# Loads of rows on one queue, parameters prepared beside the normalisation, and the scan's factors copied by ScalarE

## What was changed

Every row tile is issued by SyncE. GpSimd's queue loads the gate weights first, then the parameters, then the constants; a mask constant (`msk32`) is gone. On ScalarE the exponentials of the parameters stand behind the statistics of the normalisation; on VectorE the gate's weights are copied after the third batch is applied, and the parameters are made before the last batch is applied. GpSimd writes the first exponents without waiting for the applied rows. The factors `CF` have two buffers, zeroed once, and ScalarE copies them (`carries`, 31 of each 32 elements) where VectorE multiplied by a mask. The diff, cut to its core:

```diff
@@ -107,11 +107,11 @@
         GP = [at("GP%d" % i, 41024 + 1024 * i, 1024) for i in range(4)]
         LAB = [at("LAB%d" % i, 45120 + 1024 * i, 1024) for i in range(2)]
         SEV = at("SEV", 47168, 256); STT = at("STT", 47424, 256)
-        CF = at("CF", 47680, 256)
+        CF = [at("CF%d" % i, 47680 + 256 * i, 256) for i in range(2)]
         HB = [at("HB%d" % i, 48192 + 264 * i, 264) for i in range(2)]
         YST = [at("YST%d" % i, 48720 + 512 * i, 512) for i in range(2)]
         LA = at("LA", 49744, 512); CB = at("CB", 50256, 512); A128 = at("A128", 50768, 512)
-        MK = at("MK", 51280, 128); IO = at("IO", 51408, E2S); KM = at("KM", 51544, 32)
+        MK = at("MK", 51280, 128); IO = at("IO", 51408, E2S)
         JB = at("JB", 51576, 1); FLC = at("FLC", 51584, 1)
         KE = at("KE", 51592, 128); KGB = at("KGB", 51720, NE); bcol = at("bcol", 51736, 32)
@@ -503,14 +503,6 @@
         @block.scalar
         def act_program(s):
-            for j in range(1, 2 * NT, 2):
-                s.dma_start(out=u_tile(j), in_=x_src(j)).then_inc(ld_x[batch_of(j)], 16)
-            s.wait_ge(ld_p1, 16 * 6)
-            for ten in (P1A, P1T, P2A, P2T):
-                s.activation(ten[:, :], ten[:, :], AF.Exp).then_inc(s_exp, 1)
-            s.wait_ge(v_la, 2)
-            s.activation(A128[:, :], A128[:, :], AF.Exp).then_inc(s_a128, 1)
             for k in range(len(LNB)):
                 a, e = LNB[k]
@@ -527,6 +519,11 @@
                 s.activation(STA[:, S_S + a:S_S + e], STA[:, S_T1 + a:S_T1 + e], AF.Sqrt).then_inc(s_rt, 1)
             s.wait_ge(v_q1, 1)
             s.activation(STA[:, S_Q1:S_Q1 + 16], STA[:, S_T2:S_T2 + 16], AF.Sqrt).then_inc(s_q1, 1)
+            s.wait_ge(ld_p1, 16 * 6)
+            for ten in (P2A, P2T, P1A, P1T):
+                s.activation(ten[:, :], ten[:, :], AF.Exp).then_inc(s_exp, 1)
+            s.wait_ge(v_la, 2)
+            s.activation(A128[:, :], A128[:, :], AF.Exp).then_inc(s_a128, 1)
             def decays(b):
@@ -547,10 +544,20 @@
                 s.copy(YST[b % 2][:, :], bass.AP(PY[b % 2], 0, [[1024, 128], [512, 2], [192, 2], [1, 128]])
                        ).then_inc(s_y, 1)
+            def carries(b):
+                if b >= 2:
+                    s.wait_ge(v_sc, b - 1)
+                s.copy(bass.AP(CF[b % 2], 1, [[256, 128], [32, 8], [1, 31]]),
+                       bass.AP(A128, b * 8, [[512, 128], [1, 8], [0, 31]])).then_inc(s_cf, 1)
             decays(0)
             decays(1)
+            entries(0)
+            s.wait_ge(s_a128, 1)
+            s.wait_ge(v_cf, 2)
+            carries(0)
+            carries(1)
             s.wait_ge(u_ok, 2 * NT)
-            entries(0)
             entries(1)
             decays(2)
             for b in range(NB):
@@ -565,6 +572,8 @@
                     outputs(b - 1)
                 if b + 2 < NB:
                     entries(b + 2)
+                if b > 0 and b + 1 < NB:
+                    carries(b + 1)
             outputs(NB - 1)
@@ -642,22 +651,6 @@
         @block.vector
         def dve_program(v):
             seq = Seq(v_seq)
-            v.wait_ge(ld_p1, 16 * 6)
-            v.tensor_tensor(CB[:, :], P1B[:, :], P1C[:, :], ALU.mult).then_inc(seq.up(), 1)
-            v.wait_ge(v_seq, seq.n)
-            v.wait_ge(s_exp, 2)
-            v.scalar_tensor_tensor(LA[:, :], P1A[:, :], -1.0, P1T[:, :], ALU.mult, ALU.mult).then_inc(v_la, 1)
-            v.tensor_tensor(CB[:, :], CB[:, :], P1T[:, :], ALU.mult).then_inc(seq.up(), 1)
-            v.wait_ge(v_la, 1)
-            v.tensor_scalar_mul(A128[:, :], LA[:, :], 128.0).then_inc(v_la, 1)
-            v.wait_ge(s_exp, 4)
-            v.scalar_tensor_tensor(P2A[:, :], P2A[:, :], -1.0, P2T[:, :], ALU.mult, ALU.mult).then_inc(v_la2, 1)
-            v.wait_ge(t_gw, 1)
-            v.memset(gwT[:, :], 0.0).then_inc(seq.up(), 1)
-            v.wait_ge(v_seq, seq.n)
-            v.tensor_copy(bass.AP(gwT, 0, [[256, 128], [32, 8], [1, 16]]),
-                          bass.AP(PS[2], 0, [[512, 128], [16, 8], [1, 16]])).then_inc(v_gw, 1)
             def done(ins):
                 ins.then_inc(seq.up(), 1)
@@ -691,15 +684,38 @@
                     v.scalar_tensor_tensor(u_tile(j), u_tile(j), STA[:, S_S + j:S_S + j + 1], BET[:, :],
                                            ALU.mult, ALU.add).then_inc(u_ok, 1)
+            def gate_weights():
+                v.memset(gwT[:, :], 0.0).then_inc(seq.up(), 1)
+                for i in range(2):
+                    v.memset(CF[i][:, :], 0.0).then_inc(v_cf, 1)
+                    v.memset(HB[i][:, 0:8], 0.0).then_inc(v_hb, 1)
+                v.wait_ge(v_seq, seq.n)
+                v.wait_ge(t_gw, 1)
+                v.tensor_copy(bass.AP(gwT, 0, [[256, 128], [32, 8], [1, 16]]),
+                              bass.AP(PS[2], 0, [[512, 128], [16, 8], [1, 16]])).then_inc(v_gw, 1)
+            def parameters():
+                v.wait_ge(s_exp, 2)
+                v.scalar_tensor_tensor(P2A[:, :], P2A[:, :], -1.0, P2T[:, :], ALU.mult,
+                                       ALU.mult).then_inc(v_la2, 1)
+                v.tensor_tensor(CB[:, :], P1B[:, :], P1C[:, :], ALU.mult).then_inc(seq.up(), 1)
+                v.wait_ge(s_exp, 4)
+                v.scalar_tensor_tensor(LA[:, :], P1A[:, :], -1.0, P1T[:, :], ALU.mult, ALU.mult).then_inc(v_la, 1)
+                v.wait_ge(v_seq, seq.n)
+                v.tensor_tensor(CB[:, :], CB[:, :], P1T[:, :], ALU.mult).then_inc(v_cb0, 1)
+                v.wait_ge(v_la, 1)
+                v.tensor_scalar_mul(A128[:, :], LA[:, :], 128.0).then_inc(v_la, 1)
             variances(0)
             factors(0)
             v.wait_ge(ld_gam, 32)
-            for k in range(len(LNB)):
-                if k + 1 < len(LNB):
-                    variances(k + 1)
+            last = len(LNB) - 1
+            for k in range(last):
+                variances(k + 1)
                 applied(k)
-                if k + 1 < len(LNB):
-                    factors(k + 1)
+                factors(k + 1)
+                if k == 2:
+                    gate_weights()
             def q16(c0):
@@ -707,6 +723,8 @@
             done(v.tensor_scalar_add(q16(S_T0), q16(S_V1), EPS))
             v.reciprocal(q16(S_T2), q16(S_T0)).then_inc(v_q1, 1)
+            parameters()
+            applied(last)
             v.wait_ge(s_q1, 1)
             done(v.tensor_tensor(q16(S_T1), q16(S_Q1), q16(S_Q1), ALU.mult))
             done(v.tensor_tensor(q16(S_T1), q16(S_T0), q16(S_T1), ALU.mult))
@@ -716,39 +734,32 @@
             v.tensor_scalar_add(q16(S_Q1), q16(S_Q1), 1.0).then_inc(v_qm, 1)
-            v.wait_ge(s_a128, 1)
-            v.wait_ge(u_ok, 2 * NT)
-            for i in range(2):
-                ins = v.memset(HB[i][:, 0:8], 0.0)
-            ins.then_inc(v_hb, 1)
             def masked(b):
                 for q in range(4):
                     v.wait_ge(t_m, b + 1)
                     if b >= 2:
                         v.wait_ge(t_it, b - 1)
+                    elif b == 1:
+                        v.wait_ge(u_ok, 2 * NT)
                     v.tensor_tensor(bass.AP(MB[b % 2], q * 192, [[3072, 128], [768, 4], [1, 128]]),
                                     bass.AP(PS[q], 0, [[512, 128], [128, 4], [1, 128]]),
                                     bass.AP(MK, 0, [[128, 128], [0, 4], [1, 128]]), ALU.mult).then_inc(v_m, 1)
             masked(0)
             for b in range(NB):
-                if b > 0:
-                    v.wait_ge(v_sc, b)
-                v.tensor_tensor(bass.AP(CF, 0, [[256, 128], [32, 8], [1, 32]]),
-                                bass.AP(A128, b * 8, [[512, 128], [1, 8], [0, 32]]),
-                                bass.AP(KM, 0, [[32, 128], [0, 8], [1, 32]]), ALU.mult).then_inc(v_cf, 1)
                 if b + 1 < NB:
                     masked(b + 1)
                 v.wait_ge(s_sv, b + 1)
+                if b > 0:
+                    v.wait_ge(v_sc, b)
                 v.transpose(STT[:, :], SEV[:, :]).then_inc(v_tr, 1)
                 v.wait_ge(v_tr, b + 1)
-                v.wait_ge(v_cf, b + 1)
+                v.wait_ge(s_cf, b + 1)
                 if b >= 2:
                     v.wait_ge(t_in, b - 1)
                 else:
-                    v.wait_ge(v_hb, 1)
-                v.tensor_tensor_scan(HB[b % 2][:, 8:264], CF[:, :], STT[:, :], 0.0,
+                    v.wait_ge(v_hb, 2)
+                v.tensor_tensor_scan(HB[b % 2][:, 8:264], CF[b % 2][:, :], STT[:, :], 0.0,
                                      ALU.mult, ALU.add).then_inc(v_sc, 1)
@@ -1000,8 +1011,12 @@
             g.memset(ONE[:, :], 1.0)
             g.memset(ZB[:, :], 0.0).then_inc(p_zb, 1)
-            for dst, src in ((P1A, p1a), (P1T, p1t), (P1B, p1b), (P1C, p1c), (P2A, p2a), (P2T, p2t)):
+            g.dma_start(out=GW[0:16, :], in_=gw).then_inc(ld_const, 16)
+            for dst, src in ((P2A, p2a), (P2T, p2t), (P1A, p1a), (P1T, p1t), (P1B, p1b), (P1C, p1c)):
```

(38 more changed lines are left out.)

## The program it belongs to

```python
def layer(x, ...):
    x = x + attn(layernorm(x), ...)   # the part the change touches
    x = x + ffn(layernorm(x), ...)    # routed experts, untouched
def attn(x, ...):
    xn = layernorm(x) * ln_gamma + ln_beta
    dt = exp(log_dt)
    dA = exp(-exp(log_A) * dt[:, None])      # 1024 features x 64 states
    dB = B_param * dt[:, None]
    def step(h, u):                          # over 4096 tokens
        h = dA * h + dB * u[..., None]
        y = einsum('dn,bdn->bd', C_param, h) + D_param * u
        return (h, y)
    _, ys = scan(step, zeros, xn)
    return x + einsum('btd,ed->bte', y, W_out) + b_out
```

## Where the time went without the edit

| what | before |
|---|---|
| time, median of 3 runs | 2692.34 us |
| the profiled execution: time, span of the slowest core | 2695.03 us, 2693.4 us |
| ScalarE busy, 25 to 50, 50 to 75, 75 to 150 us | 8.60, 3.62, 65.09 us |
| VectorE busy, 75 to 100, 100 to 125, 125 to 150, 150 to 175 us | 6.94, 14.65, 19.43, 24.19 us |
| DMA share and GB/s, 0 to 25, 25 to 50, 50 to 75 us | 0.91 and 283, 1.00 and 342, 0.60 and 178 |
| 300 to 600 us: PE, VectorE, ScalarE, GpSimd busy | 258.44, 264.64, 152.37, 205.01 us |
| PE busy over the whole span | 2336.3 us (87%) |

### Profiler output for the unedited kernel

One profiled execution on the slowest core, in us unless ns is written; L12 is line 12 of the kernel. 1 busy time (PEld: TensorE's weight loads), 2 busy tenths in 40 slices (PEclk: granted clock), 3 DMA queues, 4 the chain that ended last, 5 costly groups with the idle time before them and its releaser, 6 DMA issues.

```text
span 2693.4 us, 38273 instructions; the slowest of 8 cores (2672.9 to 2693.4 us)
## 1 busy us (share of the span) xinstructions
PE 2336.3 (87%) x15444; PEld 1243.5 (46%) x15444; DVE 814.8 (30%) x1223; ACT 483.2 (18%) x736; POOL 594.4 (22%) x362
## 2 busy tenths in 40 slices
PE   0008888885888999999996899999999999999999
PEld 0007777774444434444442444444444444444444
DVE  0488889883322232000000111111111111111132
ACT  1825555451222110000000100100000000110000
POOL 0007667662554301210000000010000000000120
PEclk9999999997999999999998999999999999999999
DMA  9003443336655642720019354373243171718982
GB/s 298 0 16 93 101 104 103 99 101 208 231 198 197 201 156 98 246 109 32 32 52 309 130 195 156 136 291 123 90 156 144 60 265 47 265 47 291 317 283 107
DMA packets 130973, 410.05 MB, mean 152 GB/s; under 512 B 21728, under 2 KB 62688, under 8 KB 125936
## 3 DMA queue, kind: packets, MB, share of 16 engines
q1 hardware_dynamic: 102960, 223.54, 25.8%
q0 software_dynamic: 25536, 175.68, 18.4%
q10 hardware_dynamic: 2304, 8.39, 0.9%
HBM read 512.12 MB, written 108.27 MB: 230 GB/s over the span
## 4 chain that ended last, share of the span: by engine, by line
PE 76%; DVE 6%; DMA 5%; issue 4%; ACT 4%; SPq 3%; POOL 1%; DVEq 0%; ACTq 0%; POOLq 0%
PE ps L453 24%; PE py L438 12%; PE ps L347 8%; PE ps L385 6%; PE ps L387 6%; PE py L408 5%; DVE MB L730 3%; PE ps L267 3%; PE py L498 2%; PE ps L481 2%; PE ps L483 2%; PE py L246 2%; PE ps L246 2%; PE py L282 1%; DMA partd<-ZST 1%
## 5 line engine op out<-in xcount | busy, mean ns | idle before, releaser
L267 PE MATMUL ps<-GP,E 32*128 32x128 f32 x4096 | 146.0, 293 | 185.4 <-POOL GP L1025 130.7
L267 PEld LDWEIGHTS ps<-GP,E 32*128 32x128 f32 x4096 | 133.9, 202 | 197.7 <-issue 197.7
L453 PE MATMUL ps<-X1b,XTE 128*128 128x512 f32 x512 | 224.1, 596 | 0.0
L453 PE MATMUL ps<-X1a,XTE 128*128 128x512 f32 x512 | 223.3, 594 | 0.0
L347 PE MATMUL ps<-WOT,YG 128*128 128x512 f32 x512 | 222.4, 592 | 0.0
L453 PE MATMUL ps<-X1c,XTE 128*128 128x512 f32 x480 | 208.5, 592 | 0.0
L385 PE MATMUL ps<-XT,WS 128*128 128x512 f32 x384 | 196.1, 592 | 0.0
L387 PE MATMUL ps<-XT,WS 128*128 128x512 f32 x384 | 196.1, 592 | 0.0
L1010 POOL TENSOR_TENSOR E<-LA,IO 128x1056 f32<-128x1056 f32 x64 | 139.0, 2172 | 227.2 <-DVE U L691 188.4
L730 DVE TENSOR_TENSOR MB<-ps,MK 128x512 f32<-128x512 f32 x256 | 165.7, 709 | 34.5 <-PE ps L267 34.5
L1025 POOL TENSOR_TENSOR GP<-E,CB 128x1024 f32<-128x1024 f32 x64 | 151.4, 2366 | 93.3 <-ACT E L534 81.5
(11 more groups left out here) (222 smaller groups left out, 2609.9 us busy)
## 6 DMA issues: line engine op xcount, KB each, us to landing
LAB<-lad SPq DMA_DIRECT2D x64, 512.0 KB, 4.3
xsd<-ZB SPq DMA_DIRECT2D x47, 512.0 KB, 5.5
XS<-xsd SPq DMA_DIRECT2D x47, 512.0 KB, 4.7
ysd<-YB SPq DMA_DIRECT2D x47, 512.0 KB, 3.0
ytd<-YST SPq DMA_DIRECT2D x256, 32.0 KB, 1.8
YG<-ytd SPq DMA_DIRECT2D x4, 2048.0 KB, 12.2
XL<-xo SPq DMA_DIRECT2D x16, 512.0 KB, 6.4
WS<-ws SPq DMA_DIRECT2D x2, 4096.0 KB, 28.8
```

What stands on the lines that cost most here:

```text
L267: ins = t.matmul(PS[q][:, g * 128:g * 128 + 128], past, GP[b % 4][r, k * 128:k * 128 + 128], start=nh == 0, stop=nh == 1, tile_position=(3 ...
L453: ins = t.matmul(PS[2 + h][:, :], XTE[:, c * 128:(c + 1) * 128], X1[s % 3][:, o:o + 512], start=c == 0, stop=c == 7, skip_group_check=True)
```

## Timing with the edit

Run time went down by 3.1%.

| what | before | after |
|---|---|---|
| time, median (in the runs beside each other) | 2691.81 us | 2608.35 us |
| ratio | | 0.9692, 95% interval 0.9671 to 0.9712 |
| profiled execution: time, span of the slowest core | 2695.03, 2693.4 us | 2606.38, 2604.8 us |
| mean of the 8 cores: first product within chunks | 209.1 us | 166.7 us |
| mean of the 8 cores: one of the 64 blocks (range over cores) | 6.47 us (6.37 to 6.54) | 5.82 us (5.69 to 5.99) |

The last three rows are read on every core from the first start of the product `within` and the last start of the product `across`; a block is their distance over 64. The kernel is 3.1% faster, 83.5 us. Some executions ran in a slower state of the chip: the medians count them, which moves none of those given here by more than 3 us, and the ratios leave them out.

What follows compares the result with a forecast made beforehand. VectorE's wait for gate weights and its normalisation lag were taken to bound the start, VectorE the loop. Gains of 50 and 42 us, less 7 for new waits, gave 2692 - 85 = 2607 us, range 2578 to 2645 us.

Steps and rivals of the forecast that it cites:

- about 50 us earlier: Before the loop: earlier statistics, less queue and parameter costs, plus overlap, let the loop start about 50 us earlier.
- The parameters were priced at 7 us: Before the last normalisation batch: making the parameters stands in VectorE's way, about 7 us with the waits.
- the 6 us expected: Before the loop: first exponents, exponentials and kernels run beside the last batch and give 6 us or so back.
- One queue: Row loading at the start: issuing all rows on one queue should cost only 2 to 5 us.
- 18 us in place of 72.6: Start: the second batch of statistics begins once first rows are in and factors asked for, 18 instead of 72.6 us.
- 5.9 us a block: Loop: VectorE stops being the limit and a block falls to 5.9 us, saving 42 us over 64 blocks.
- GpSimd's round: Loop: GpSimd's work and its wait for the exponential, 6.0 us, become the next limit; products should shorten without colliding factors.
- The 7 us taken off for new waits: Whole kernel: new waits of the longer ScalarE program return 7 us of the summed gain.
- The other side: Rows at half rate delay statistics to 120 us; GpSimd holds blocks at 6.4 us; about 2650 us; within-2% chance 0.11.

Runs made afterwards that it cites:

- the new start alone: The kernel after, with the scan's factors made by VectorE again (one buffer, mask constant and loop order as before): 2648.92 us, ratio 0.984.
- the new loop alone: The kernel before, with only the scan's factors copied by ScalarE into two buffers, start as before: 2650.15 us, ratio 0.9841.

## Afterwards

### Why the prediction was right

The forecast was 2607 us within 2578 to 2645 us, and 2608.35 us was measured. The main cause is in two equal parts. VectorE had stood in front of the normalisation waiting for the gate's weights, which landed at 68.4 us: the new start alone took the kernel from 2691.34 to 2648.92 us. And VectorE had spent 2.25 us a block on the scan's factors while it was the busiest engine of the loop: the copies on ScalarE alone took it to 2650.15 us. The two gains, 42.4 and 41.2 us, each within about 6 us, add to the whole 83.5 us. The forecast's sum, 50 + 42 - 7 = 85 us, came so near partly by luck: in the profiles the mean core gained 42.4 us before the loop, 41.9 us in it and 3.8 us behind it, so the first term was too high by about as much as was taken off for another reason.

**The start, "about 50 us earlier": 42.4 us.** The mechanism held. Moving only the wait for the gate's weights behind the third batch gave 2659.1 us, and ScalarE's idle time there fell from 30.84 to 1.22 us. The second batch of statistics was expected at 18 us and began at 20.8 us (before, at 72.6 us); rows on one queue were expected to cost 2 to 5 us and ScalarE waited 5.10 + 2.95 us for them. The larger miss is the last batch of the normalisation, four tiles that VectorE applies after it has made the parameters. The parameters were priced at 7 us, and the stretch from the last factors of the normalisation (135.3 us) to that batch (142.7 us) was 7.4 us; but the batch itself took 16.4 us where it had taken 9.7 us, because GpSimd's first exponents and products now run beside it: of its eight instructions four took 1.27 us, and the four that started inside an instruction of GpSimd took 2.92 to 2.97 us and ended 1.1 us behind it. That the first kernels run beside the batch gave back 8.8 us (7.8 us from the last applied row to the first product, 16.6 us before), a little over the 6 us expected. This slowing of 6.7 us is the term that the sum left out. Between the two cores shown these steps add up: 51.8 us of earlier statistics, less 2.95, 7.4 and 6.7 us, plus 8.8 us, make 43.6 us, and the first product came 43.2 us earlier.

**One queue.** The sum treated it as a small cost. It is a gain: with the rows split over two queues again the kernel took 2628.03 us, 19.7 us more, 15.4 us of it before the loop, since ScalarE's issues held its own first statistics back from 9.4 to 32.4 us. The forecast had this inside its "18 us in place of 72.6" without naming it.

**The loop, "5.9 us a block", 42 us: 5.82 us in the mean of the cores, 41.9 us.** The size was right and the reason for it wrong. GpSimd's round (products, exponents, wait for the exponential) was named as the next limit at 6.0 us, shortening when the products no longer collide with the factors. They did shorten, from 2.48 to 2.29 us, but the round is not the limit: with half of each product left out from the fifth block on, a block stayed at 5.85 us. With the loads of decays (512 KB a block, the input of one of ScalarE's exponentials) left out it fell to 5.57 to 5.59 us on every core, with TensorE busy 195.5 of 200 us. So a block is 5.58 us, nearly all of it TensorE's work, plus what the loads of decays and the in-order programs around them add, 0.1 to 0.4 us by core; that addition is also the spread of the cores. Whether the latency of the loads, their place behind the stores in SyncE's program or their traffic adds it stays open. The slowest core of the profile gained 34.5 us in its loop (418.1 to 383.6 us), less than the mean.

**The 7 us taken off for new waits** were not a loss of the longer ScalarE program that any run isolates. That they matched the slower last batch is luck. The 3.8 us gained behind the loop were not forecast, and no run explains them: the new start alone showed 0.8 us of it, the new loop alone 1.6 us.

**The other side,** rows at half the rate and the loop held at 6.4 us, did not come: the block was 5.82 us, and the third batch waited 2.95 us for its rows.

### What to carry to other kernels

An engine that runs its program in order must not wait for a late and small load in front of work whose inputs are there: here one such wait, for weights used only much later, cost 32 us, and issuing half of the rows from ScalarE, which also had to compute on them, cost 20 us. When work is taken off the busiest engine of a pipelined loop, count the gain down to the next floor, not by the work removed (0.65 us of 2.25 us here), and look for that floor in every round of waits, the loads of each block too. Work moved beside another stage has a price there: the last batch took 6.7 us more beside GpSimd. The two halves of this change touch different stages, and priced apart they added up.

### What the runs showed of the hardware

**A product of two SBUF tiles on VectorE beside GpSimd.** Before, the factors took 0.42 us when GpSimd was idle and 2.41 us when it was not, two blocks apart (core 1):

```profile
443.36 0.42 DVE L738 TENSOR_TENSOR CF<-A,KM 128x256 f32<-128x256 f32 x1
...
449.62 2.70 POOL L1025 TENSOR_TENSOR GP<-E,CB 128x1024 f32<-128x1024 f32 x1 [1.38 <-ACT E L534]
449.90 1.16 ACT L540 ACTIVATE MB<-LAB,JB 128x1024 f32<-128x1024 f32 x1
...
450.28 2.41 DVE L738 TENSOR_TENSOR CF<-A,KM 128x256 f32<-128x256 f32 x1
```

GpSimd's product ended at 452.32 us and VectorE's 0.37 us later, so VectorE's 0.42 us of work stood behind the whole of GpSimd's. Counted over the 64 factor products of core 1, the 16 that started with GpSimd idle took 0.42 to 0.43 us; the 48 that started inside an instruction of GpSimd took 1.06 to 4.36 us and ended 0.25 to 0.52 us behind it, or, in 12 of them, about 0.28 us behind the next one of GpSimd, which had followed at once. The last batch of the normalisation after shows it as sharply (core 2):

```profile
143.89 1.27 DVE L680 SCALAR_TENSOR_TENSOR U<-U,STA,GAM 128x1024 f32<-128x1024 f32 x1
...
144.61 2.31 POOL L1041 TENSOR_TENSOR GP<-E,CB 128x1024 f32<-128x1024 f32 x1 [2.12 <-ACT E L531]
145.08 2.92 DVE L680 SCALAR_TENSOR_TENSOR U<-U,STA,GAM 128x1024 f32<-128x1024 f32 x1
...
146.88 2.93 POOL L1025 TENSOR_TENSOR E<-LA,IO 128x1056 f32<-128x1056 f32 x1
147.93 2.97 DVE L680 SCALAR_TENSOR_TENSOR U<-U,STA,GAM 128x1024 f32<-128x1024 f32 x1
```

GpSimd's two instructions ended at 146.92 and 149.81 us, VectorE's 1.1 us behind each. The waiting goes both ways: GpSimd's exponent at 146.88 us, which began while VectorE's instruction was unfinished, took 2.93 us instead of 1.95 us. So 9.7 us of work took 16.4 us beside four instructions of GpSimd. The Trainium skill, page "SBUF — State Buffer", section "SBUF: two separate sides", says that a GpSimd operation that reads SBUF and a VectorE operation with two SBUF inputs take a shared pair of ports by an exclusive lock, so that the second waits out the first. These rows agree with it; the 12 products that waited out two instructions of GpSimd show that the second may also lose the next turn.

**TensorE's clock after a wait.** Before, the 64 records of the kernels took 3.70 us behind a wait of 2.30 us for the masks, and 2.07 us a block later without one. The granted clock of the two stretches (core 1):

```profile
442.00:446.00 4.00, 3.89 (x68) 3.70 (x72) 1.44 (x3) 0.62 (x1) 0.57 (x1) 0.57 0.52 159
449.00:451.40 2.40, 2.40 (x80) 2.11 (x72) 2.06 (x3) 2.05 (x3) 1.78 (x1) 1.00 0.08 16
```

1.00 is the higher of its two levels, 2.4 GHz; 0.57 means some 86% of the stretch at the lower, 1.2 GHz. So this wait for the masks cost its own 2.3 us and 1.6 us more. With VectorE relieved the loop was granted 1.00 on all cores, where it had been 0.96 to 0.98; with only the new loop it was 0.98 to 1.00 between 300 and 500 us, with only the new start 0.95 to 0.99. The new loop gave TensorE its clock back as well as its time.
